# A decoder on eight cores: negated maxima of two attentions as K rows of the score operands

**Trace summary.** One profiled execution on the slowest core, in us unless ns is written; L12 is line 12 of the kernel. 1 busy time (PEld: TensorE's weight loads), 2 busy tenths in 40 slices (PEclk: granted clock), 3 DMA queues, 4 the chain that ended last, 5 costly groups with the idle time before them and its releaser, 6 DMA issues.

```text
span 456.3 us, 9011 instructions; the slowest of 8 cores (451.3 to 456.3 us)
## 1 busy us (share of the span) xinstructions
PE 363.4 (80%) x3518; PEld 288.2 (63%) x3518; DVE 351.0 (77%) x784; ACT 253.9 (56%) x425; POOL 162.3 (36%) x257
## 2 busy tenths in 40 slices
PE   0897788596749788899899899999969999843337
PEld 0786456254437677678678688888858888622225
DVE  2557979979999655766899886946359688999986
ACT  2445323225225676668565556455736978988643
POOL 3904301665978542110422321402212230244220
PEclk9999979768967999999999999999989888865556
DMA  7992002232252250001333231221531300000002
GB/s 201 278 293 65 1 1 69 64 124 70 70 140 70 73 133 10 1 1 35 106 101 108 70 92 49 72 70 36 152 94 39 101 2 1 24 0 1 1 0 69
DMA packets 32922, 32.97 MB, mean 72 GB/s; under 512 B 5312, under 2 KB 30880, under 8 KB 32880
## 3 DMA queue, kind: packets, MB, share of 16 engines
q1 hardware_dynamic: 32208, 31.34, 24.8%
q10 hardware_dynamic: 672, 1.07, 0.9%
HBM read 12.40 MB, written 1.05 MB: 29 GB/s over the span
## 4 chain that ended last, share of the span: by engine, by line
PE 47%; DVE 34%; issue 7%; ACT 6%; POOL 3%; DMA 2%; SPq 0%; DVEq 0%; POOLq 0%; ACTq 0%
PE banks L1366 6%; PE banks L1403 4%; PE banks L1395 4%; PE banks L1521 3%; PE banks L1479 3%; DVE chain_m L777 3%; DVE chain_arena L870 3%; PE banks L1441 3%; PE banks L1442 3%; DVE chain_arena L914 2%; PE banks L459 2%; PE banks L1383 2%; PE banks L1683 2%; PE banks L1496 2%; DVE chain_arena L1075 2%
## 5 line engine op out<-in xcount | busy, mean ns | idle before, releaser
L777 DVE TENSOR_REDUCE chain_m<-banks 128x4 f32<-128x512 f32 x64 | 41.4, 684 | 17.6 <-PE banks L1395 17.6
L1751 POOL TENSOR_TENSOR chain_arena<-chain_arena 128x512 bf16<-128x512 f32 x24 | 28.8, 1203 | 48.0 <-ACT chain_arena L1170 47.9
L1395 PE MATMUL banks<-chain_arena 96*128 96x128 bf16 (+1 forms) x384 | 31.1, 227 | 9.0 <-issue 6.7
L1137 ACT ACTIVATE chain_xn<-chain_xa,chain_nm,chain_rs 128x256 f32<-128x256 f32 x48 | 27.6, 632 | 19.0 <-POOL chain_nm L1736 18.9
L1185 ACT ACTIVATE chain_arena<-banks 128x1024 f32<-128x1024 f32 x32 | 32.4, 1021 | 9.7 <-PE banks L1442 9.6
L1441 PE MATMUL banks<-chain_xn,of_max_bf 96*128 96x128 bf16 x256 | 35.0, 230 | 1.3 <-ACT chain_arena L1185 0.7
L1442 PE MATMUL banks<-chain_arena 97*128 97x128 bf16 (+1 forms) x256 | 34.9, 229 | 0.0
L1395 PEld LDWEIGHTS banks<-chain_arena 96*128 96x128 bf16 (+1 forms) x384 | 24.8, 102 | 15.1 <-issue 8.5
L1833 POOL TENSOR_TENSOR chain_arena<-chain_arena 128x256 f32<-128x256 f32 x16 | 18.4, 1151 | 43.3 <-DVE chain_arena L1075 43.3
L1731 POOL TENSOR_SCALAR chain_ng<-chain_sv 128x2 f32<-128x2 f32 x24 | 5.6, 234 | 76.5 <-DVE chain_sv L768 76.4
L1804 POOL TENSOR_TENSOR chain_arena<-chain_arena 128x512 f32<-128x512 f32 x16 | 20.7, 1306 | 23.5 <-DVE chain_arena L914 23.3
(11 more groups left out here) (311 smaller groups left out, 1049.6 us busy)
## 6 DMA issues: line engine op xcount, KB each, us to landing
chain_arena<-chain_arena SPq DMA_DIRECT2D x144, 128.0 KB, 2.4
chain_xn<-in_ctx SPq DMA_DIRECT2D x4, 256.0 KB, 5.4
chain_xa<-in_x SPq DMA_DIRECT2D x4, 256.0 KB, 6.1
late<-in_w1t SPq DMA_DIRECT2D x1, 1024.0 KB, 11.7
f_w2t<-in_w2t SPq DMA_DIRECT2D x1, 1024.0 KB, 14.1
out<-chain_xa SPq DMA_DIRECT2D x4, 256.0 KB, 2.4
wqkv0T<-in_wqkv0T ACTq DMA_DIRECT2D x1, 768.0 KB, 6.9
wihT<-in_whh SPq DMA_DIRECT2D x1, 768.0 KB, 7.0
```

The lines of the kernel that those rows point to most:

```text
L777: e.tensor_reduce(m, s.rearrange("p (j o) t -> p j o t", o=2), AX.X, ALU.max, negate=True).then_inc(*c.dve.now(f"{tag}_mx{u}"))
L1137: e.activation(out, source, ACT.Identity, scale=t["rs"][:, b:b + 1], bias=t["nm"][:, b:b + 1]).then_inc(*done(f"{tag}_xn{b}"))
L1395: mm = e.matmul(c.ps[:, i, c0:c0 + T], t["Sq"][0:rows, h, j, b, :], t["Sk"][0:rows, h, j, b, :], start=True, stop=True)
L1751: e.tensor_tensor(flat(t["P" + name][:, 2]), flat(t["r" + name]), flat(t["P" + name][:, 1]), ALU.subtract).then_inc(*c.pool.now(f"{tag}_{n ...
```

**Timings so far.**

| | before |
|---|---|
| time, median of 2 runs | 460.59 us (458.25 to 462.94) |
| profiled execution: its own time, span of its slowest core | 459.35 us, 456.3 us |
| spans of the eight cores | 451.3 to 456.3 us |
| TensorE matmul busy | 363.4 us (80%), 3518 matmuls |
| VectorE, ScalarE, GpSimd busy | 351.0 (77%), 253.9 (56%), 162.3 us (36%) |
| chain of waits that ended last | TensorE 47%, VectorE 34%, issue 7%, ScalarE 6%, GpSimd 3%, DMA 2% |

**Reference program.**

```python
...
scores = jnp.einsum('bhqd,bhkd->bhqk', q, k) * SCALE   # 16 heads of 16, 128 x 128 each
...                                                    # "b": masked keys get a huge negative score
p = exp(scores - max over k) / sum
out = jnp.einsum('bhqk,bhkd->bhqd', p, v)
...
```

**Patch.** In the attentions "b" and "x", `Sk` gets three rows of ones (ahead of time, by DMA) and `Sq` three rows with the three terms of the negated maxima (by DMA from `mT`, one transfer for each of the two sequences). The second score matmul then has 99 or 100 rows and the one-hot matmuls are gone. Maxima, split, transpose and copy are done for one sequence at a time; the first sequence's transpose comes ahead of the last step of first scores, which waits for its copy, as both use PSUM bank 0. Attention "1" keeps its one-hot matmuls, with 48 rows in place of 96. All five program orders (`ORDER`) are new; the order of sync has the additional steps of the transfers.

```diff
+MAX_ROW = {"b": ROWS + 1, "x": ROWS}
...
 def softmax_scalar(e, c, tag):
...
-    e.wait_ge(*pe(f"{tag}_mT"))
-    e.copy(t["mT"], ps[0:3 * H * B, 0, :].bitcast(BF16)[:, 0:T]).then_inc(*done(f"{tag}_mT"))
-    yield
+    for b in range(B):
+        e.wait_ge(*pe(f"{tag}_mT{b}"))
+        e.copy(t["mT"][:, b], ps[0:3 * H, 0, :].bitcast(BF16)[:, 0:T]).then_inc(*done(f"{tag}_mT{b}"))
+        yield
...
+def maxima_tensor(e, c, tag, k, b):
+
+    e.wait_ge(*c.pool.at(f"{tag}_m3_{b}"))
+    e.transpose(c.ps[:, 0, :].bitcast(BF16)[0:3 * H, 0:T], c.t["m3"][:, b].rearrange("p i h -> p (i h)"), k["ident_bf"][:]).then_inc(*c.pe.now(f"{tag}_mT{b}"))
...
 def softmax_tensor(e, c, tag, k, masked=False):
...
     for v in range(2 * B):
         if v:
             e.wait_ge(*dve(f"{tag}_mx{2 * v - 1}"))
+        if v == 2 * B - 1:
+            e.wait_ge(*act(f"{tag}_mT0"))
         for i, mm in scores(e, c, v, ROWS + masked):
             mm.then_inc(*done(f"{tag}_s{2 * v + i}"))
         yield
-    half = ps[:, 0, :].bitcast(BF16)
-    e.wait_ge(*pool(f"{tag}_m3"))
-    e.transpose(half[0:3 * H * B, 0:T], flat(t["m3"][:]), k["ident_bf"][:]).then_inc(*done(f"{tag}_mT"))
-    yield
-    rows = ROWS + masked
+        if v == 2 * B - 2:
+            e.wait_ge(*dve(f"{tag}_mx{2 * v}"))
+            maxima_tensor(e, c, tag, k, 0)
+            yield
+    maxima_tensor(e, c, tag, k, 1)
+    yield
+    rows = MAX_ROW[tag] + 3
     for u in range(2 * B):
         b, o = u // 2, u % 2
         if u == 0:
-            e.wait_ge(*act(f"{tag}_mT"))
+            e.wait_ge(*act(f"{tag}_mT1"))
         else:
             e.wait_ge(*act(f"{tag}_ex{u - 1}" if o else f"{tag}_ou{b - 1}"))
+        if o == 0:
+            e.wait_ge(c.spread[f"max{b}"], 16 if masked else 32)
         for i in range(2):
             for j in range(KT):
                 for x in range(2):
                     h, c0 = 4 * i + 2 * x + o, T * (2 * j + x)
-                    n = KT * B * h + B * j + b
-                    own = k["of_max_bf"][0:3 * H * B, n:n + 1].broadcast_to([3 * H * B, T])
-                    e.matmul(ps[:, i, c0:c0 + T], own, t["mT"], start=True, stop=False)
-                    mm = e.matmul(ps[:, i, c0:c0 + T], t["Sk"][0:rows, h, j, b, :], t["Sq"][0:rows, h, j, b, :], start=False, stop=True)
+                    mm = e.matmul(ps[:, i, c0:c0 + T], t["Sk"][0:rows, h, j, b, :], t["Sq"][0:rows, h, j, b, :], start=True, stop=True)
...
 def sync_turn(e, c, k, at):
...
+                if name == "k" and part == 0 and tag in MAX_ROW:
+                    r = MAX_ROW[tag]
+                    e.dma_start(t["Sk"][r:r + 3].rearrange("p h j b t -> p (h j b) t"), k["ones_bf"][:]).then_inc(c.spread["one"], 16)
...
+        if tag in MAX_ROW:
+            r = MAX_ROW[tag]
+            for b in range(B):
+                e.wait_ge(*c.act.at(f"{tag}_mT{b}"))
+                e.dma_start(t["Sq"][r:r + 3, :, :, b].rearrange("p h j t -> p (h j) t"), t["mT"][:, b]).then_inc(c.spread[f"max{b}"], 16)
+                yield
```

More of the change, by code:

```diff
@@ L91 @@
         c_m2 a_pad c_va c_mask a_ng a_rs a_nm a_qk3 a_ac1 a_ac3 a_ac4 a_ac5 b_ng b_rs b_nm b_kr b_q3 b_k3 b_mb0
-        b_xb0 b_mb1 b_xb b_m1 b_d1 b_m2 b_m3 f_ng f_rs f_nm 1_ng 1_rs 1_nm 1_q3 1_k3 1_m1_0 1_d1_0 1_m2_0 1_m3_0 1_m1_1 1_d1_1 1_m2_1 1_m3_1 x_ng x_rs x_nm x_q3 x_k3 x_m1 x_d1 x_m2 x_m3 g_ng g_rs g_nm
+        b_xb0 b_mb1 b_xb b_m1_0 b_d1_0 b_m2_0 b_m3_0 b_m1_1 b_d1_1 b_m2_1 b_m3_1 f_ng f_rs f_nm 1_ng 1_rs 1_nm 1_q3 1_k3 1_m1_0 1_d1_0 1_m2_0 1_m3_0 1_m1_1 1_d1_1 1_m2_1 1_m3_1 x_ng x_rs x_nm x_q3 x_k3 x_m1_0 x_d1_0 x_m2_0 x_m3_0 x_m1_1 x_d1_1 x_m2_1 x_m3_1 g_ng g_rs g_nm
         g_pad
@@ L114 @@
     "act": """
-        c_c a_xn0 a_xn1 a_xnT a_q a_k a_v a_s a_exp a_fc b_xn0 b_xn1 b_q1 b_k1 b_q2 b_k2 b_mT b_ex0 b_ex1 b_ou0 b_ex2 b_ex3
+        c_c a_xn0 a_xn1 a_xnT a_q a_k a_v a_s a_exp a_fc b_xn0 b_xn1 b_q1 b_k1 b_q2 b_k2 b_mT0 b_mT1 b_ex0 b_ex1 b_ou0 b_ex2 b_ex3
         b_ou1 b_oc f_xn0 f_xn1 f_xnT f_gelu f_e f_giT f_rz f_n f_hc 1_xn0 1_xn1 1_xnT 1_q1 1_k1 1_q2 1_k2 1_v 1_mT0 1_ex0 1_ex1 1_ou0
         1_mT1 1_ex2 1_ex3 1_ou1 1_oc
-        x_xn0 x_xn1 x_xnT x_q1 x_k1 x_q2 x_k2 x_v x_mT x_ex0 x_ex1 x_ou0 x_ex2 x_ex3 x_ou1 x_oc g_xn0 g_xn1 g_q1 g_bc g_xqT g_c0
+        x_xn0 x_xn1 x_xnT x_q1 x_k1 x_q2 x_k2 x_v x_mT0 x_mT1 x_ex0 x_ex1 x_ou0 x_ex2 x_ex3 x_ou1 x_oc g_xn0 g_xn1 g_q1 g_bc g_xqT g_c0
         g_c1 g_w1 g_c2 g_c3 g_w3 g_th0 g_c4 g_c5 g_w5 g_th1 g_ab1 g_c6 g_c7 g_w7 g_th2 g_ab2 g_th3 g_ab3 g_ro0 g_ro1""".split(),
@@ L127 @@
         c_T a_T a_q a_k a_v a_sc0 a_sc1 a_st a_fT a_e0 a_e1 a_e2 a_e3 a_e4 a_e5 a_e6 a_pr b_T b_s0 b_s1 b_s2 b_s3
-        b_s4 b_s5 b_s6 b_s7 b_mT b_t0 b_t1 b_u0 b_t2 b_t3 b_u1 b_uT b_oT b_pr f_T f_h f_lg f_gi f_alT f_rz f_nn f_hT
+        b_s4 b_s5 b_mT0 b_s6 b_s7 b_mT1 b_t0 b_t1 b_u0 b_t2 b_t3 b_u1 b_uT b_oT b_pr f_T f_h f_lg f_gi f_alT f_rz f_nn f_hT
         f_sv f_o 1_T 1_q 1_k 1_v 1_s0 1_s1 1_s2 1_s3 1_mT0 1_t0 1_t1 1_u0 1_s4 1_s5 1_s6 1_s7 1_mT1 1_t2 1_t3 1_u1
-        1_uT 1_oT 1_pr x_T x_q x_k x_v x_s0 x_s1 x_s2 x_s3 x_s4 x_s5 x_s6 x_s7 x_mT x_t0
+        1_uT 1_oT 1_pr x_T x_q x_k x_v x_s0 x_s1 x_s2 x_s3 x_s4 x_s5 x_mT0 x_s6 x_s7 x_mT1 x_t0
         x_t1 x_u0 x_t2 x_t3 x_u1 x_uT x_oT x_pr g_bb g_T g_h0 g_h1 g_h2 g_h3 g_aT g_sb g_o0 g_o1""".split(),
@@ L137 @@
     "pool": (
-        "01p0101101333031131210222010011213103330000312233223023223212021310210301330213202123110231030321021"
-        "2311121030030303220332222"
+        "10001011p3331301131212220010011123310331000031233220230323232212202310211030133021302212131012031033"
+        "023102231121121003030320320323222"
     ),
     "vector": (
-        "ppp01pw3ppp111pppp1p1p1p000ww00w10w1w010ww1w1113ww3w310033310110231010310202233032232030112113130332"
-        "3131122220302002002220022333333233111222202211020121111310011303000012303200321w33331232031310121121"
@@ L144 @@
-        "2212300002003002211111111333333320030000020122112222332032333331100112213222212211031313302200200313"
-        "0033110032123133111221112222101122111101011310101133010011320300330300233230003323023330230230203222"
-        "3022220220022320232332232023322"
+        "ppw10pp3ppppppp11p1p00p1011ww10w00w10w0ww1w1311ww1w0313101133320101030310022233330232230011211303132"
+        "3131122230202002020220023323333323111022221210201221113100330010001120320032133133320302331112121211"
+        "1320320000020022311111111333333300020000201113222322222013331333001111221232212220330113230022003310"
@@ L147 @@
+        "w303110021323133111221221122111021211101011103011130310013123000333202303020300203303302023230233223"
+        "0223220202302232232332202023322"
     ),
     "scalar": (
-        "p1p0pppp1p1pwp101p0p0p13031010310303ww332322112121132200020023133131131w0102022120312030310313101313"
-        "0120120132020210132032130123130120312323200020332023132313113020201201221312023130031010111211320323"
-        "230300223130121332310201313121w221202120112031011030101313011321312312023001201203200332300333003030"
@@ L152 @@
-        "23323220303223222222002223322"
+        "pppp1p00pppp101ppw11p01001313030133w302322311211213220020010233313311011w010021322020312303013110132"
+        "1302132012030120232030230123101320123132103210023030323132321311020201012321w21202313030101111022113"
+        "2302303031002233123012303131211312120w21221032011021301103011032113103112312302020301212032030323030"
+        "3302300223003203322233322022202223322"
     ),
     "tensor": (
-        "10pppppppp1pp113p0101p0pw010w1w30w011w30311w001113w1302303010202123233323032312130132122022131220120"
@@ L156 @@
-        "1012013013023031031310302312301201320131120230123013210202101323021230203130320213230320123233120102"
-        "1321010123023101020132130101321032031031012013232031232132030132120213131321232121010310213102320203"
-        "110131030210230201302302323231231203020012123023333023222202023032203322"
+        "10pppppppppp10p0111p01pw01310w3w0w0131w13w10131001w0130213302002123233332330212130113212223012212012"
+        "0100121030301303231013031303012312012023121320213203210310202032130230120211303321203203032121323301"
@@ L159 @@
+        "3120212130101202310102301312010131303202101312012032321312031230301321203213213213120121013013120102"
+        "23023103101310120320120320320303223123120302302012012323332303222220203300223322"
     ),
     "sync": (
-        "w2w1111110000003333332222221111110000003333332222221111110000330303332222221032"
+        "21111110001000331333300w32222223w22111111000000333333222222111111000103001333330222222033221032"
     ),
@@ L188 @@
 NARROW = (("rows_of", 4), ("third", 3), ("bq1_c", KT), ("bk1_c", KT), ("bv1_c", KT), ("bqx_c", KT), ("bkx_c", KT), ("bvx_c", KT),
-          ("b1f", 1), ("bvf", KT), ("fw1", 1), ("fb1", 1), ("fw2", H), ("own", 1), ("of_max", H * B))
+          ("b1f", 1), ("bvf", KT), ("fw1", 1), ("fb1", 1), ("fw2", H), ("own", 1), ("of_max", H))
```

(58 more changed lines are left out.)

**Forecast.** TensorE was taken to bound the kernel where the change acts. Of 16 us removed, 14 remain after transposes and some 12 reach the end; the tail returns 2: 460.6 - 12 + 2, about 450 us, range 440 to 459.

**After the run.** Run time went up by 9.3%.

| | before | after |
|---|---|---|
| time, median | 460.52 us (458.25 to 464.86, 10 runs) | 503.26 us (500.88 to 505.98, 11 runs) |
| after to before | | 1.0933, 95% interval 1.0898 to 1.0968 |
| profiled execution: spans of the cores | 451.3 to 456.3 us | 490.2 to 503.2 us |
| TensorE busy, matmuls | 363.4 us, 3518 | 406.5 us, 3270 |

What follows compares the result with a forecast made beforehand.

Steps and rivals of the forecast that it cites:

- row counts only for the second scores: Second score matmuls of b and x: added K rows don't lengthen them, 0.06 us apart with 96 or 97 rows.
- the step that lets some 12 of the 16 us removed reach the end: Whole kernel: about 14 us left after transposes; VectorE and chain latencies take part of the path, so some 12 us gained.
- 256 x 0.059 us: One-hot matmuls of two attentions: each costs 0.059 us by start spacing, 15.0 us at full clock, taken as 16 us.
- three stretches: Where the change acts: TensorE bounds, busy 34.1, 76.8 and 38.7 of 40, 80 and 40 us.
- The cost given to the transfers of the maxima: Kernel end, chain 2 nearly alone: 2 to 3 us shows of transfers of about 1.9 us, twice per attention.
- The rival that was named: In-order queues meet sixteen transfers too early, each stalls TensorE 1.9 us, 30 us in all: 475 us; slower given 0.05.

**Why the prediction was wrong.**

The forecast was 450 us, from removing 256 one-hot matmuls in two attentions (b and x) that it took to be bound by TensorE; measured were 503.26 us against 460.52.

**The main cause of the outcome is a part of the change that the forecast gave no term: the one-hot matmuls of attention 1 went from 96 rows to 48.** They alternate with transposes of 128 rows, and at 48 rows each pair takes 0.42 us in place of 0.17 at the full clock, on 128 pairs of a core. With 96 rows put back and everything else of the change kept, the kernel took 459.34 us (ratio to before 1.0002). With the 48 rows alone put into the kernel before, it took 510.12 us against 459.42. The forecast spoke of row counts only for the second scores, which start 0.06 us apart with 96 and 97 rows, and put the 48 rows beside 128 at nothing without a reason. They aren't free: with half as many changes between the row counts, the same matmuls took 0.29 us a pair and the kernel 473.47 us, and with 65 rows it took 458.96, as before. The Trainium skill has a rule that fits in "TensorEngine Tiling (Array Packing)", section Tiling Modes: the array can work as one tile of 128 rows or as tiles of 64 or 32, and "Changing tiling mode (not just tile) drains the TensorE". The traces agree with it so far as 48 rows pay at each change and 65 don't; that the 48-row matmuls run in another mode is an inference, which no trace shows.

**The gain itself was mis-sized, in the step that lets some 12 of the 16 us removed reach the end.** That TensorE's busy time is not what its matmuls cost was right: 256 x 0.059 us is 15 us of work, and not the 35 us busy that the profile shows for their line. But left out by themselves in the kernel before, these matmuls were worth 3.4 us (455.83 us against 459.25, ratio 0.9921). The forecast read three stretches in which TensorE is busy for 34.1 of 40, 76.8 of 80 and 38.7 of 40 us as the bound where the change acts. The 80 us of them, from 220 us on, hold none of the removed matmuls, and in the last, 340 to 380 us, TensorE is busy for only 35.2 to 35.9 of 40 us on six of the eight cores. In the stage of b the granted clock fell from 0.93 to 0.89 and returned some 3 of the 7.6 us removed there, and no other engine got further ahead; in the stage of x part became idle time. The chain of waits fits this: TensorE's share fell from 47% to 40%, and ScalarE's rose from 6% to 10%, VectorE's from 34% to 36%.

**The cost given to the transfers of the maxima, 2 to 3 us at the end, didn't show.** Without the wait for them ahead of the second scores, the kernel with 96 rows took 459.60 us, against 459.34 with it. The rival that was named, sixteen transfers that each stall TensorE and 475 us, points to the side on which the time came out, but isn't what happened: with all sixteen in place and 96 rows, nothing of the loss is left.

**Open:** the whole change with 96 rows is at 1.0002 of before and the removal alone at 0.9921, so the rest of the change costs some 0.8%. The wait for the transfers can be no more than some 1.5 us of it; which other part it is wasn't tried. The clock in the stage of b (120 to 215 us) doesn't tell the two apart: 0.84 to 0.89 on the cores with the whole change and 96 rows, 0.86 to 0.89 with the removal alone. And 48 rows cost 51 us in the kernel before, but only 44 with the rest of the change; why isn't shown.

**What to carry to other kernels.**

Fewer rows are not cheaper rows: before a matmul is cut below the 65 rows that were free here, between matmuls of 128, compare the start-to-start spacing in the timeline, and if it must be cut, put matmuls of one row count next to each other. Read every number that a diff changes, in the stages it isn't about, too. And what work on a busy engine is worth is tested by leaving it out, since an engine that is busy for 84 to 88% of the stages in question, as here, may give back a quarter of what is removed.

**What the runs showed of the hardware.**

- Changing between 128 and 48 rows costs TensorE (0.42 - 0.17) / 2 = 0.12 us each time at the full clock; two pairs with two changes took 0.58 us, which is 2 x 0.17 + 2 x 0.12. With 65 or 96 rows in place of 48 a pair takes 0.17 to 0.18 us, as if nothing were changed.
- A TensorE that is busy on record can lose its clock. These busy times of the kernel after (first two columns as before: the stretch, then TensorE's matmuls; the clock is the third number from the end) show it without a gap and at half of its 2.4 GHz, with nothing but pairs of 128 and 48 rows. The pairs had run at the full clock until about 338 us, where the step from one to the next grows from 0.42 to 0.63 us. The kernel before was at 0.98 to 1.00 in this stage (260 to 300 us, all cores), and with half the changes of row count all cores were at 1.00 there.

```profile
339.50:343.70 4.20, 4.20 (x15) 1.92 (x14) 0.00 (x0) 0.46 (x1) 0.00 (x0) 0.50 0.00 0
```

- Removing matmuls can lower the clock of those that stay: from 0.91 to 0.93 on the eight cores to 0.86 to 0.89 in the stage of b (120 to 215 us), with 128 matmuls fewer and nothing else changed.
